# A state-space kernel on one core: two waits moved ahead of the input product, and the softplus series moved off VectorE

## Chip, core and metric

The kernel runs on one core of a Trainium2 chip. The metric is the device time of one execution in microseconds (us); lower is better. The core has TensorE (PE), VectorE (DVE), ScalarE (ACT), GpSimd (POOL) and SyncE (SP, here the queue that issues every transfer). Each engine has its own instruction stream and works in order; the streams meet only at semaphores.

## What is computed

The input has 8 images of 1024 tokens and 64 channels. Two Mamba-2 layers, six Mamba-1 layers and a mixture of 8 experts follow. For this change the state-space layer matters. For both kinds it is, per channel d of 128 and state s of 16:

```python
u, z = in_proj(x)                      # 64 -> 128 + 128
uc = silu(causal_conv4(u) + cb)
B, C, dt_raw = projections             # from x (Mamba-2) or uc (Mamba-1)
dt = softplus(dt_raw + dt_b)           # one value per channel and token
h[t] = exp(dt[t] * A) * h[t-1] + dt[t] * uc[t] * B[t]     # for each of 16 states
y[t] = sum_s h[t] * C[t] + D * uc[t]
out = (y * silu(z)) @ out_w            # Mamba-2 with an RMS norm before out_w
```

In Mamba-2 the decay is the same for all 16 states of a channel, in Mamba-1 each state has its own. Softplus is computed as relu(v) + log(1 + e) with e = exp(-|v|). The log is the smaller of two values: the ACT engine's Ln(1 + e), and a cubic series in e that is exact where e is tiny. Up to a constant the series is ((e - 0.75)^2 + rest) * e / 3.

## The kernel before

The eight layers times eight images give 64 items, in order: items 0 to 15 are Mamba-2, 16 to 63 Mamba-1. Each item is a tile of 128 channels by 1024 tokens (two halves of 512), and its scan has 16 steps, one for each state s. All engines run a `body(q, first, left)` per item q; items 2 to 9 and 22 to 61 are bodies of a hardware loop of two items, where a semaphore is compared with a value computed in registers; the others are written out with constants. In the steps s of item q the engines do, in this order:

- PE: `spread_b` for s + 1 (a selecting matmul copies row s + 1 of B to all 128 partitions, into one of two pairs of PSUM banks, `bbc`), the sum over states `sum_states` for s - 2, and then its share of `before(q + 1, s)`, the projections of the next item: z in step 0, convolution in 2 and 3, B and C in 5 and 6, step size in 7 and 8. `block_scale` (the norm's mean of item q + 2) is in step 4, the output of item q - 1 (`after`) in 9 and 11.
- DVE: `input_term` multiplies dtu by the spread B in PSUM (the "product"), and `states` runs the scan from it to `hst[s % 4]`. In steps 10 to 12 lies the series for item q + 1 in `step_size`, four half-item scalar_tensor_tensor instructions: j = 0 (add the rest, times e, in place in a PSUM bank, `qbank`) behind the scans of 10 and 11, and j = 1 (a third of it, minimum with Ln) between product and scan of 11 and 12.
- POOL: `product(q, s)`, state times row s of C, to `prod`; `gated` in 2, `block_in` in 7, `split` of B into bf16 parts in 9, dt and dtu of item q + 1 (`step`, `scaled_step`) in 10 to 12, `residual` in 13 or 15.
- ACT: the evictions of the projections with their bias (`projected`: z and convolution in 1 to 4, B and C in 6 and 7, step size as Abs and Relu in 8 and 9), SiLU (4, 5), exponent, Square and Ln for the softplus (`log_parts`: 8 to 11), and for Mamba-1 one decay exp(dt * A_s) per state (`decay`, some steps ahead by the table `ahead`; decay s also waits for scan s - 4, whose buffer it takes). Two table loads per item switch between SiLU and Ln/Exp.
- SP: in each step the broadcast of row s of C; in 5, 11, 12, 13 and 15 the other transfers of the next items.

Two PSUM banks, `pbank` and `qbank`, are shared by all projections, the series and the norms. `qbank` takes the Square of the first half in slot 8 of ACT, and that of the second half in slot 11, once DVE is through with the first.

Of the kernel before, what the change touches and what calls it, by code (L numbers as in the profile page):

```python
# [13 lines left out]
P = 128  # L14
B = 8
L = 1024
HL = 512
# [107 lines left out]
N_CONSTS = 6  # L125
# [5 lines left out]
REST = 3.0 - HALF_B ** 2  # L131
ABOVE_ONE = 1.0 + 2.0 ** -23


def build(nc, a, out):
# [15 lines left out]
    with ctx:  # L151
# [6 lines left out]
        cst = sb("cst", [P, 4])  # L158
        eps_c, one_c, half_b, eps2_c = cst[:, 0:1], cst[:, 1:2], cst[:, 2:3], cst[:, 3:4]
        gate_of = sb("gate_of", [P, E])  # L160
# [135 lines left out]
        class Scans:  # L296


            def __init__(self):
# [19 lines left out]
                self.poly_in = of("poly_in")  # L319
# [205 lines left out]
        def _(pool):  # L525
# [14 lines left out]
            nc.gpsimd.memset(cst[:, 2:3], HALF_B).then_inc(consts, 1)  # L540
# [43 lines left out]
            def scan_part():  # L584
# [37 lines left out]

                def step(m, h):

                    cols = slice(h * HL, (h + 1) * HL)
                    pool.wait_ge(ph.poly, 4 * m.n + 2 * h + 2)
# [41 lines left out]
                in_slot = 7  # L668
# [4 lines left out]
                def body(q, first, left):  # L673
                    if first:
                        split(q)
                        for h in range(2):
                            step(q, h)
                            scaled_step(q, h)
                    for s in range(NS):
                        product(q, s)  # L680
                        if not first and s == 2:
                            gated(q + -1)
                        if left > 0 and s == split_slot:
                            split(q + 1)
# [27 lines left out]
        def _(act):  # L712
# [21 lines left out]
            def scan_part():  # L734
# [14 lines left out]
                ahead = {0: (1, 2), 1: (3,), 2: (4, 5), 3: (6,)}  # L749
                ahead.update({s: (s + 2,) for s in range(5, NS - 2)})  # L750
# [12 lines left out]
                def scale(m, s):  # L763
# [8 lines left out]
                    if s == 5:  # L772
# [3 lines left out]
                    if s == 6:  # L776
# [3 lines left out]
                def projected(m, s):  # L780

                    w, col = wpre[m.par], COLS[m.kind]
                    if s in (1, 2, 3, 4):
                        h, z = (s - 1) % 2, s < 3
                        act.wait_ge(ph.pre_mm, U * m.n + s)
                        if s == 1:
# [3 lines left out]
                    if s in (6, 7):  # L790
                        h = s - 6
# [12 lines left out]
                    if s in (8, 9):  # L804
                        h = s - 8
# [3 lines left out]
                        if s == 8:  # L809
# [6 lines left out]
                def silus(m, s):  # L816

                    if s == 4:
# [3 lines left out]
                    if s == 5:  # L822
                        wait(act, ph.yz, m.n - 1)
                    if s in (4, 5):
                        nc.scalar.activation(us[m.par][:, s - 4, :], raw[:, s - 4, :], ACT.Silu).then_inc(ph.us, 1)
                    if s == 7 and not m.m1:
# [4 lines left out]
                def tables(m, s):  # L831

                    if s == 3:
                        act.preload_act_table_set(SILU)
                    if s == (5 if m.m1 else 8):
                        act.preload_act_table_set(LN_EXP)

                def log_parts(m, s):

                    if s in (8, 9):  # L840
# [702 lines left out]
```

## Time and profile before

| | us |
|---|---|
| median of three runs | 4191.46 (4189.44 to 4191.90) |
| profiled execution, own time | 4188.81 |
| its span | 4187.0 |
| granted TensorE clock, mean | 0.97 of full speed |
| DVE busy | 3867.8 (92%) |
| PE busy | 3476.5 (83%) |
| POOL busy | 3141.4 (75%) |
| ACT busy | 2243.8 (54%) |

The span runs from the first to the last instruction of the profiled execution. Loads and preparation take about the first 60 us, the first item's head goes up to 91 us, the scans up to about 3810 us, and the experts take the rest. A busy share counts only the time in which an instruction of that engine is at work; waits are not in it. In rows of the timeline the idle time before an instruction is in brackets, with what ended it; neighbours on DVE, ACT and POOL can overlap a little, since an instruction's duration reaches to the arrival of its last result.

### The profile page before, as it was taken

How to read it: one execution, taken by the hardware profiler on the slowest of the kernel's cores; microseconds unless marked ns; L12 is line 12 of the kernel's file. 1: busy time of each engine (PE TensorE's matmuls, PEld its weight loads, DVE VectorE, ACT ScalarE, POOL GpSimd, SP SyncE). 2: the span in 40 equal slices, each digit the busy share in tenths (PEclk: the TensorE clock that was granted, in tenths of full speed). 3: DMA queues.
4: the chain of work that ended last, by engine and by line, in shares of the span. 5: the costliest groups of instructions: out<-in, count | busy, mean ns of one | idle time of the engine just before them, and what ended most of it. 6: DMA issues, size and time to landing. Idle time of an engine off the chain costs nothing. (4 is left out here: it accounts for less than half of the span.)

```text
span 4187.0 us, 39891 instructions
## 1 busy us (share of the span) xinstructions
PE 3476.5 (83%) x9265; PEld 1354.0 (32%) x9424; DVE 3867.8 (92%) x2838; ACT 2243.8 (54%) x2692; POOL 3141.4 (75%) x1786
## 2 busy tenths in 40 slices
PE   3888888888888888888888888888888888886888
PEld 1333333333333333333333333333333333332222
DVE  3999999999999999999999999999999999996555
ACT  2333333345666655566555665556655566554665
POOL 3888888888888888888888888888888888883000
PEclk9999999999999999999999999999999999998999
DMA  5555455555555545555455554555545554542332
GB/s 153 169 173 173 166 168 178 180 180 176 171 172 169 171 162 168 167 169 169 164 165 168 171 168 161 169 168 166 169 163 171 165 170 167 166 157 97 116 114 90
DMA packets 250058, 677.96 MB, mean 162 GB/s; under 512 B 55840, under 2 KB 74016, under 8 KB 249856
## 3 DMA queue, kind: packets, MB, share of 16 engines
q1 hardware_dynamic: 249984, 677.10, 49.6%
q8 instruction: 31, 0.51, 0.0%
q14 instruction: 43, 0.35, 0.0%
HBM read 620.69 MB, written 22.74 MB: 154 GB/s over the span
## 5 line engine op out<-in xcount | busy, mean ns | idle before, releaser
L603 POOL TENSOR_TENSOR prod<-hst,c_sb 128x1024 f32<-128x1024 f32 x1024 | 2416.3, 2360 | 606.2 <-DVE hst L1343 583.3
L1343 DVE TENSOR_TENSOR_SCAN hst<-dA,psum 128x1024 f32<-128x1024 f32 x1024 | 2340.1, 2285 | 83.5 <-DVE psum L1332 24.4
L1051 PE MATMUL psum<-prod,ident 128*128 128x512 f32 x4096 | 1993.3, 610 | 1.7 <-POOL prod L603 1.7
L1332 DVE TENSOR_TENSOR psum<-dtu,psum 128x1024 f32<-128x1024 f32 x1024 | 1236.9, 1208 | 3.0 <-POOL dtu L639 3.0
L745 ACT ACTIVATE dA<-dt,wpost 128x1024 f32<-128x1024 f32 x768 | 872.3, 1143 | 416.3 <-DVE hst L1343 408.2
L1041 PE MATMUL psum<-bcp,select 128*128 128x512 bf16 x1889 | 594.2, 390 | 587.9 <-DVE hst L1343 571.1
L1051 PEld LDWEIGHTS psum<-prod,ident 128*128 128x128 f32 x4096 | 799.3, 195 | 668.5 <-issue 519.1
L1041 PEld LDWEIGHTS psum<-bcp,select 128*128 128x128 bf16 x2048 | 140.2, 98 | 1365.3 <-DVE hst L1343 1258.9
L1071 PE MATMUL psum<-xin,wpre 128*128 128x512 f32 (+1 forms) x960 | 394.8, 615 | 25.6 <-DMA xin<-R 23.2
L789 ACT ACTIVATE raw<-psum 128x512 f32<-128x512 f32 x128 | 75.9, 594 | 458.2 <-PE psum L1071 458.2
L1454 DVE TENSOR_TENSOR hid<-hid,gbc 128x1024 f32<-128x1024 f32 x128 | 152.7, 1221 | 117.1 <-ACT hid L992 116.9
L1071 PEld LDWEIGHTS psum<-xin,wpre 128*128 128x128 f32 (+1 forms) x960 | 146.7, 190 | 241.3 <-issue 235.7
L789 ACT ACTIVATE raw<-psum,wpre 128x512 f32<-128x512 f32 x128 | 88.0, 687 | 212.2 <-PE psum L1071 212.1
L1071 PE MATMUL psum<-us,wpre 128*128 128x512 f32 x384 | 196.1, 592 | 0.0
L992 ACT ACTIVATE hid<-psum,b 128x1024 f32<-128x1024 f32 x128 | 136.9, 1109 | 66.3 <-PE psum L1237 66.2
L630 POOL TENSOR_TENSOR dt<-raw,logs 128x512 f32<-128x512 f32 x128 | 162.1, 1267 | 1.7 <-DVE logs L1358 1.7
L639 POOL TENSOR_TENSOR dtu<-dt,us 128x512 f32<-128x512 f32 x128 | 162.5, 1270 | 0.2
L1248 PE MATMUL psum<-hid,w 128*64 128x512 f32 x512 | 134.5, 639 | 26.5 <-DVE hid L1454 26.4
L644 POOL TENSOR_TENSOR y<-y,us 128x1024 f32<-128x1024 f32 x64 | 150.8, 2356 | 3.2 <-ACT y L862 3.2
L856 ACT ACTIVATE psum<-raw,cst 128x512 f32<-128x512 f32 x64 | 44.3, 692 | 192.1 <-DVE logs L1358 192.1
L1237 PE MATMUL psum<-xn,w 64*128 64x512 f32 x512 | 133.8, 640 | 12.0 <-ACT hid L992 12.0
L813 ACT ACTIVATE raw<-psum,wpre 128x512 f32<-128x512 f32 x128 | 86.9, 679 | 103.8 <-PE psum L1071 103.7
(154 smaller groups left out, 2219.5 us busy)
## 6 DMA issues: line engine op xcount, KB each, us to landing
c_sb<-bc_rows SPq DMA_DIRECT2D x1024, 512.0 KB, 3.7
gbc<-gate_rows SPq DMA_DIRECT2D x64, 512.0 KB, 7.5
xin<-stage SPq DMA_DIRECT2D x192, 128.0 KB, 3.7
wpre<-wall_dram_m SPq DMA_DIRECT2D x48, 322.0 KB, 4.2
xin<-R SPq DMA_DIRECT2D x64, 128.0 KB, 3.6
bc_rows<-rows SPq DMA_DIRECT2D x64, 128.0 KB, 3.7
wpre<-wall_dram_m SPq DMA_DIRECT2D x16, 386.0 KB, 4.4
b_parts<-b_parts SPq DMA_DIRECT2D x64, 96.0 KB, 3.7
```

The lines of the kernel that those rows point to most:

```text
L603: nc.gpsimd.tensor_tensor(prod[g_par(s)][:], hst[s % 4][:], c_sb[s % 4][:], ALU.mult).then_inc(ph.prod, 1)
L630: nc.gpsimd.tensor_tensor(dt[m.par][:, cols], relu[:, cols], logs[:, cols], ALU.add).then_inc(ph.dt, 1)
L639: nc.gpsimd.tensor_tensor(dtu[m.par][:, cols], dt[m.par][:, cols], us[m.par][:, 0, cols], ALU.mult).then_inc(ph.dtu, 1)
L644: nc.gpsimd.tensor_tensor(y1[:], y1[:], us[m.par][:, 1, :], ALU.mult).then_inc(ph.yz, 1)
L745: nc.scalar.activation(dA[s % 4][:], dt[q.par][:], ACT.Exp, scale=wpost[q.par][:, V_A + s:V_A + s + 1]).then_inc(ph.da, 1)
L789: nc.scalar.activation(raw[:, int(z), h * HL:(h + 1) * HL], banks[h], ACT.Identity, bias=bias).then_inc(ph.pre_ev, 1)
L1041: last = nc.tensor.matmul(bbc[g_par(s)][:, h, :], select[:, s, :], bcp[q.par][:, h * HL:(h + 1) * HL], start=True, stop=True)
L1051: i = nc.tensor.matmul(ypsum[:, h, :], ident[:], prod[g_par(s)][:, h * HL:(h + 1) * HL], start=(s == 0), stop=(s == NS - 1))
L1071: i = nc.tensor.matmul(bank, lhsT[k], rhs[k], start=(k == 0), stop=(k == n - 1))
L1332: nc.vector.tensor_tensor(bbc_flat[g_par(s)], dtu[q.par][:], bbc_flat[g_par(s)], ALU.mult).then_inc(ph.dbu, 1)
L1343: nc.vector.tensor_tensor_scan(hst[s % 4][:], dA[s % 4 if q.m1 else q.par][:], bbc_flat[g_par(s)], 0.0, ALU.mult, ALU.add).then_inc(ph.sca ...
L1454: nc.vector.tensor_tensor(hid[j % 4][:], hid[j % 4][:], gbc[j // 2][:], ALU.mult).then_inc(f_hg, 1)
```

## The change

1. On DVE the waits for the decay (`ph.da`) and for POOL's product of four steps ago (`ph.prod`) go from in front of the scan to in front of the product of the same step.
2. The series leaves DVE but for its minimum. ACT takes Square of (e - 0.75) / sqrt(3) and adds the rest with an Identity, both in `absx` in SBUF, for both halves in its slots 7 and 8; POOL multiplies by e (`cubic`, slots 7 and 8); DVE takes the minimum with Ln (`log_part`, a tensor_tensor, between product and scan of steps 10 and 11). Ln of each half goes to `qbank` in ACT's slots 10 and 11, and the second waits for the first minimum.
3. Convolution, B and C, step size and the norm's mean go one step sooner on PE; both z evictions are in ACT's slot 1, and all later evictions, SiLUs, table loads, the norm's Ln and Exp and the first exponents go one slot sooner. `ahead` and POOL's `in_slot` follow.

```diff
@@ POOL
+                def cubic(m, h):
+                    cols = slice(h * HL, (h + 1) * HL)
+                    pool.wait_ge(ph.poly_in, 4 * m.n + 2 * h + 2)
+                    nc.gpsimd.tensor_tensor(absx[:, cols], absx[:, cols], expx[:, cols], ALU.mult).then_inc(ph.cubic, 1)
...
-                in_slot = 7
+                in_slot = 6
+                cubic_slots = (7, 8)
@@ ACT
-                ahead = {0: (1, 2), 1: (3,), 2: (4, 5), 3: (6,)}
-                ahead.update({s: (s + 2,) for s in range(5, NS - 2)})
+                ahead = {0: (1, 2), 1: (3, 4), 2: (5,)}
+                ahead.update({s: (s + 2,) for s in range(4, NS - 2)})
...
-                    if s in (1, 2, 3, 4):
-                        h, z = (s - 1) % 2, s < 3
+                    for u in {1: (1, 2), 2: (3,), 3: (4,)}.get(s, ()):
+                        h, z = (u - 1) % 2, u < 3
...
-                    if s in (8, 9):
-                        cols = slice((s - 8) * HL, (s - 7) * HL)
-                        act.wait_ge(ph.pre_ev, U * m.n + s - 1)
+                    if s in (7, 8):
+                        h = s - 7
+                        cols = slice(h * HL, (h + 1) * HL)
+                        act.wait_ge(ph.pre_ev, U * m.n + s)
                         nc.scalar.activation(expx[:, cols], absx[:, cols], ACT.Exp, scale=-1.0).then_inc(ph.ex, 1)
-                        if s == 8:
-                            wait(act, ph.poly, 4 * (m.n - 1) + 4)
-                            act.wait_ge(ph.ex, 2 * m.n + 1)
-                            nc.scalar.activation(qbank, expx[:, cols], ACT.Square, bias=half_b).then_inc(ph.poly_in, 1)
+                        act.wait_ge(ph.ex, 2 * m.n + h + 1)
+                        nc.scalar.activation(absx[:, cols], expx[:, cols], ACT.Square, bias=half_b, scale=SERIES).then_inc(ph.poly_in, 1)
+                        act.wait_ge(ph.poly_in, 4 * m.n + 2 * h + 1)
+                        nc.scalar.activation(absx[:, cols], absx[:, cols], ACT.Identity, bias=rest_c).then_inc(ph.poly_in, 1)
                     if s in (10, 11):
                         h = s - 10
                         cols = slice(h * HL, (h + 1) * HL)
                         act.wait_ge(ph.ex, 2 * m.n + h + 1)
-                        wait(act, ph.dt, 2 * m.n)
-                        nc.scalar.activation(logs[:, cols], expx[:, cols], ACT.Ln, bias=one_c).then_inc(ph.ln, 1)
-                        if s == 11:
-                            act.wait_ge(ph.poly, 4 * m.n + 2)
-                            nc.scalar.activation(qbank, expx[:, cols], ACT.Square, bias=half_b).then_inc(ph.poly_in, 1)
+                        act.wait_ge(ph.pre_ev, U * (m.n + 1))
+                        wait(act, ph.poly, 2 * m.n + h)
+                        nc.scalar.activation(qbank, expx[:, cols], ACT.Ln, bias=one_c).then_inc(ph.ln, 1)
@@ PE
-                    if s in (2, 3):
-                        h = s - 2
+                    if s in (1, 2):
+                        h = s - 1
                         pe.wait_ge(ph.pre_ev, U * m.n + 1 + h)
...
-                    if s in (5, 6):
-                        h = s - 5
+                    if s in (4, 5):
+                        h = s - 4
...
-                    if s in (7, 8):
-                        h, o = s - 7, COLS[m.kind]["dt"]
+                    if s in (6, 7):
+                        h, o = s - 6, COLS[m.kind]["dt"]
...
-                        if left > 1 and s == 4 and (q + 2).m1:
+                        if left > 1 and s == 3 and (q + 2).m1:
@@ DVE
                     if s == 0:
                         dve.wait_ge(ph.dtu, 2 * q.n + 2)
-                    dve.wait_ge(ph.bbc, g + 1)
-                    nc.vector.tensor_tensor(bbc_flat[g_par(s)], dtu[q.par][:], bbc_flat[g_par(s)], ALU.mult).then_inc(ph.dbu, 1)
-
-                def states(q, s):
-
-                    g = NS * q.n + s
                     if q.m1:
                         dve.wait_ge(ph.da, decays(q) + (s + 1))
                     elif s == 0:
                         dve.wait_ge(ph.da, q.n + 1)
+                    wait(dve, ph.prod, g - 3)
+                    dve.wait_ge(ph.bbc, g + 1)
+                    nc.vector.tensor_tensor(bbc_flat[g_par(s)], dtu[q.par][:], bbc_flat[g_par(s)], ALU.mult).then_inc(ph.dbu, 1)
+
+                def states(q, s):
+
+                    g = NS * q.n + s
                     dve.wait_ge(ph.dbu, g + 1)
-                    wait(dve, ph.prod, g - 3)
                     nc.vector.tensor_tensor_scan(hst[s % 4][:], dA[s % 4 if q.m1 else q.par][:], bbc_flat[g_par(s)], 0.0,
...
-                    if j == 0:
-                        dve.wait_ge(ph.ex, 2 * m.n + h + 1)
-                        dve.wait_ge(ph.poly_in, 2 * m.n + h + 1)
-                        nc.vector.scalar_tensor_tensor(out=qbank, in0=qbank, scalar=REST, in1=ex, op0=ALU.add, op1=ALU.mult).then_inc(ph.poly, 1)
-                    if j == 1:
-                        dve.wait_ge(ph.poly, 4 * m.n + 2 * h + 1)
-                        dve.wait_ge(ph.ln, 2 * m.n + h + 1)
-                        nc.vector.scalar_tensor_tensor(out=ln, in0=qbank, scalar=1.0 / 3.0, in1=ln, op0=ALU.mult, op1=ALU.min).then_inc(ph.poly, 1)
+                    dve.wait_ge(ph.cubic, 2 * m.n + h + 1)
+                    dve.wait_ge(ph.ln, 2 * m.n + h + 1)
+                    wait(dve, ph.dt, 2 * m.n)
+                    nc.vector.tensor_tensor(logs[:, cols], absx[:, cols], qbank, ALU.min).then_inc(ph.poly, 1)
...
-                mid_steps = {11: 1, 12: 3}
-                end_steps = {10: 0, 11: 2}
+                log_slots = (10, 11)
```

## Rows read from the trace of the kernel before

**Rows 1.** The page, busy time, share of the span and instructions of each engine.
```profile
PE 3476.5 (83%) x9265; PEld 1354.0 (32%) x9424; DVE 3867.8 (92%) x2838; ACT 2243.8 (54%) x2692; POOL 3141.4 (75%) x1786
```

**Rows 2.** The page's costliest groups: busy us, mean ns | idle before, releaser.
```profile
L603 POOL TENSOR_TENSOR prod<-hst,c_sb 128x1024 f32<-128x1024 f32 x1024 | 2416.3, 2360 | 606.2 <-DVE hst L1343 583.3
L1343 DVE TENSOR_TENSOR_SCAN hst<-dA,psum 128x1024 f32<-128x1024 f32 x1024 | 2340.1, 2285 | 83.5 <-DVE psum L1332 24.4
...
L1332 DVE TENSOR_TENSOR psum<-dtu,psum 128x1024 f32<-128x1024 f32 x1024 | 1236.9, 1208 | 3.0 <-POOL dtu L639 3.0
...
L1358 DVE SCALAR_TENSOR_TENSOR logs<-psum,logs 128x512 f32<-128x512 f32 x128 | 87.5, 683 | 1.8 <-ACT logs L853 1.7
L1354 DVE SCALAR_TENSOR_TENSOR psum<-psum,raw 128x512 f32<-128x512 f32 x128 | 86.2, 674 | 37.7 <-ACT psum L847 36.9 <-ACT psum L856 0.8
```

**Rows 3.** The product's line alone: duration ns minimum, median, maximum.
```profile
L1332 DVE TENSOR_TENSOR psum<-dtu,psum x1024: 1203/1206/1230, 91.0 to 3806.0; 128x1024 f32<-128x1024 f32 x171
```

**Rows 4.** Timeline of DVE in item 0, steps 1 and 4: start, duration (us).
```profile
94.58 1.21 DVE L1332 TENSOR_TENSOR psum<-dtu,psum 128x1024 f32<-128x1024 f32 x1
95.82 2.29 DVE L1343 TENSOR_TENSOR_SCAN hst<-dA,psum 128x1024 f32<-128x1024 f32 x1
98.02 1.21 DVE L1332 TENSOR_TENSOR psum<-dtu,psum 128x1024 f32<-128x1024 f32 x1
...
104.92 1.21 DVE L1332 TENSOR_TENSOR psum<-dtu,psum 128x1024 f32<-128x1024 f32 x1
106.16 2.29 DVE L1343 TENSOR_TENSOR_SCAN hst<-dA,psum 128x1024 f32<-128x1024 f32 x1
```

**Rows 5.** Timeline of DVE in a looped Mamba-1 item, steps 0, 6 and 10 to 11.
```profile
2062.71 1.21 DVE L1332 TENSOR_TENSOR psum<-dtu,psum 128x1024 f32<-128x1024 f32 x1
2064.10 2.29 DVE L1343 TENSOR_TENSOR_SCAN hst<-dA,psum 128x1024 f32<-128x1024 f32 x1 [0.19 <-DVE psum L1332]
...
2084.01 1.21 DVE L1332 TENSOR_TENSOR psum<-dtu,psum 128x1024 f32<-128x1024 f32 x1
2085.31 2.29 DVE L1343 TENSOR_TENSOR_SCAN hst<-dA,psum 128x1024 f32<-128x1024 f32 x1
...
2101.51 0.67 DVE L1354 SCALAR_TENSOR_TENSOR psum<-psum,raw 128x512 f32<-128x512 f32 x1
2102.09 1.22 DVE L1332 TENSOR_TENSOR psum<-dtu,psum 128x1024 f32<-128x1024 f32 x1
2103.22 0.68 DVE L1358 SCALAR_TENSOR_TENSOR logs<-psum,logs 128x512 f32<-128x512 f32 x1
2103.82 2.27 DVE L1343 TENSOR_TENSOR_SCAN hst<-dA,psum 128x1024 f32<-128x1024 f32 x1
```

**Rows 6.** Timeline of ACT in that item, from the first Abs to Ln.
```profile
2090.95 0.69 ACT L813 ACTIVATE raw<-psum,wpre 128x512 f32<-128x512 f32 x1 [1.66 <-PE psum L1071]
...
2092.10 1.15 ACT L745 ACTIVATE dA<-dt,wpost 128x1024 f32<-128x1024 f32 x1
2093.14 0.62 ACT L843 ACTIVATE raw<-raw 128x512 f32<-128x512 f32 x1
2093.80 0.69 ACT L847 ACTIVATE psum<-raw,cst 128x512 f32<-128x512 f32 x1
...
2098.17 0.71 ACT L853 ACTIVATE logs<-raw,cst 128x512 f32<-128x512 f32 x1
```

**Rows 7.** Timeline of PE, DVE and ACT in a Mamba-2 item, steps 9 and 10.
```profile
585.33 1.08 PE L1133 MATMUL psum<-y_sq,mean_c 128*64 128x512 f32 x4 [0.36 <-ACT raw L814]
585.96 1.21 DVE L1332 TENSOR_TENSOR psum<-dtu,psum 128x1024 f32<-128x1024 f32 x1
586.54 0.69 ACT L869 ACTIVATE grstd<-psum,cst 128x512 f32<-128x512 f32 x1 [0.59 <-PE psum L1133]
587.12 1.32 ACT L853 ACTIVATE logs<-raw,cst 128x512 f32<-128x512 f32 x2
```

**Rows 8.** Timeline of POOL ahead of item 0's first step, last instruction.
```profile
89.74 1.27 POOL L639 TENSOR_TENSOR dtu<-dt,us 128x512 f32<-128x512 f32 x1
```

More of the change, by code:

```diff
@@ L131 @@
 REST = 3.0 - HALF_B ** 2
+SERIES = 3.0 ** -0.5
 ABOVE_ONE = 1.0 + 2.0 ** -23
@@ L318, in __init__ @@
                 self.gsq, self.grs = of("gsq"), of("grs")
-                self.poly_in = of("poly_in")
+                self.poly_in, self.cubic = of("poly_in"), of("cubic")
                 self.dbu, self.scan, self.y1, self.poly, self.dt, self.dtu = (
@@ L676, in body @@
                         for h in range(2):
+                            cubic(q, h)
                             step(q, h)
@@ L682, in body @@
                             gated(q + -1)
+                        if left > 0 and s in cubic_slots:
+                            cubic(q + 1, cubic_slots.index(s))
                         if left > 0 and s == split_slot:
@@ L821, in silus @@
                         wait(act, ph.skipped, m.n - 1)
-                    if s == 5:
+                    if s == 4:
                         wait(act, ph.yz, m.n - 1)
-                    if s in (4, 5):
-                        nc.scalar.activation(us[m.par][:, s - 4, :], raw[:, s - 4, :], ACT.Silu).then_inc(ph.us, 1)
-                    if s == 7 and not m.m1:
+                    if s in (3, 4):
+                        nc.scalar.activation(us[m.par][:, s - 3, :], raw[:, s - 3, :], ACT.Silu).then_inc(ph.us, 1)
+                    if s == 6 and not m.m1:
                         act.wait_ge(ph.pre_ev, U * m.n + 6)
@@ L932, in body @@
                                 decay_all(q + 1)
-                        if left > 0 and s == 3:
+                        if left > 0 and s == 2:
                             tables(q + 1, s)
@@ L1089, in before @@
                             pe.wait_ge(ph.m_ev, m.since + 1)
-                        wait(pe, ph.poly, 4 * m.n)
+                        wait(pe, ph.poly, 2 * m.n)
                         if m.image_in(MID_MEAN + 2) is not None:
@@ L1330, in input_term @@
                         dve.wait_ge(ph.dtu, 2 * q.n + 2)
+                    if q.m1:
+                        dve.wait_ge(ph.da, decays(q) + (s + 1))
+                    elif s == 0:
+                        dve.wait_ge(ph.da, q.n + 1)
+                    wait(dve, ph.prod, g - 3)
                     dve.wait_ge(ph.bbc, g + 1)
@@ L1364, in mid_centre @@
                     nc.vector.tensor_tensor(xc[b % 2][:], xm[b % 2][:], pbank, ALU.subtract).then_inc(mid_xc, 1)
-                mid_steps = {11: 1, 12: 3}
-                end_steps = {10: 0, 11: 2}
+                log_slots = (10, 11)
                 def body(q, first, left):
                     if first:
-                        for j in range(4):
-                            step_size(q, j)
+                        for h in range(2):
+                            log_part(q, h)
                     for s in range(NS):
                         input_term(q, s)
-                        if left > 0 and s in mid_steps:
-                            step_size(q + 1, mid_steps[s])
+                        if left > 0 and s in log_slots:
+                            log_part(q + 1, log_slots.index(s))
                         states(q, s)
-                        if left > 0 and s in end_steps:
-                            step_size(q + 1, end_steps[s])
                         if s == 14 and q.image_in(MID_MEAN) is not None:
```

50 lines of the change are left out of this document (23 added, 27 removed).

## The prediction

> **What bounds the kernel now.** I read the page first, for shares [rows 1]: VectorE (DVE) is busy 92% of the span, GpSimd (POOL) 75%, TensorE (PE) 83% and ScalarE (ACT) 54%. A busy share is an average over stages, so I then read the groups [rows 2]: 1024 scans of 2285 ns and 1024 input products of 1208 ns are 3577 of DVE's 3868 us, and all idle time before them is 86.5 us. POOL's products waited 583 us in sum for DVE's scans: POOL follows. The timeline gives the beat. In a Mamba-2 item a step is 3.44 us (product 1.24 before the scan's start, scan 2.20 before the next product's start, although it lasts 2.29: back to back they overlap by 0.08) [rows 4]. Nothing but DVE's own order sets it. So the scan stage ends when DVE has no more to do, and a microsecond taken from or added to DVE in it is a microsecond of the kernel; work on the other engines is free until something they make is late for DVE.
>
> **The two removed DVE instructions.** Each item has two half-item series steps (L1354), which pass away altogether. 128 of them are busy 86.2 us [rows 2], but they overlap their neighbour: from 2101.51 to the next product at 2102.09 is 0.58 us [rows 5]. 126 of them lie inside the beat (those of item 0 lie before it): 126 x 0.58 = 73 us saved. The minimum (L1358) stays, as a tensor_tensor of the same size with one PSUM input; it takes 0.68 us there, and with another DVE instruction between product and scan the product's end is covered. I keep 0.60 for it from start to start (2103.22 to 2103.82 [rows 5]). If the new form were as short as the product per column (1208 / 1024 x 512 = 604 ns) that would give up to 10 us more; if it were as dear as the longest tensor_tensor that fits, 0.69, it would be nothing. I take the same value as now.
>
> **The two moved waits.** A scan now waits for three things: its decay (da), its own product (dbu), and POOL's old product (prod). Steps 1 to 3 of item 0 have dbu alone and the gap is 1.24 us (94.58 to 95.82); later Mamba-2 steps have dbu and prod, and the gap is 1.24 or 1.25 (104.92 to 106.16) [rows 4]. In Mamba-1 items da is there on each step: 1.30 us (2084.01 to 2085.31), and 1.39 at the start of an item (2062.71 to 2064.10) [rows 5]. None of these waits is for anything late: the decays that I followed end some microseconds ahead, and POOL's product of four steps ago long before. It is the handling of one more satisfied wait after the product's end, 0.055 us each, and 0.10 more on steps 0 to 2 of looped items. The bill in one row: idle before the scans is 83.5 us [rows 2]. With dbu alone the gap is 1.24 less the product's median 1.206 [rows 3], 0.034 us, on the 898 scans that have no minimum in front: 31 us stay. So 83.5 - 31 = 52 us is the price of the two waits where they stand. Ahead of the product they are handled while the previous scan runs 2.2 us. Bounds: 52 saved; nothing saved; or, if waits ahead of the product can't be handled during a scan, a loss (rival 3). I take 52: in the same items the first scan after a minimum has three waits and still overlaps it by 0.08 (2103.22 + 0.68 against 2103.82) [rows 5], so satisfied waits behind a running instruction are free. What is queued behind them on DVE is only the product and its scan; a product now can't start until da and prod are there, 1.24 us sooner than now.
>
> The Trainium skill speaks against this part: VectorE: DVE Perf Modes, The DRAIN you can't avoid, measured a chain of DVE instructions as no slower with a semaphore after each, and tells authors to minimise the count of operations and not of semaphores. By that the two instructions removed count and the two waits moved give nothing; the sum would lack its second term. Here the gaps of 1.24 and 1.30 differ though the work is the same.
>
> **What goes to other engines.** POOL gets two cubics of 512 columns. The nearest row is a POOL tensor_tensor of the same shape, dtu at 1.27 us [rows 8]: 2.5 us per item, against some 9 us of waiting (583 / 64 [rows 2]), and DVE's item gets only about 2 us shorter. POOL stays under its beat; lag after the busy steps 7 to 13 stays some 5 us inside the four-step reach of the hst buffers. The rule of the Trainium skill against offloading from DVE to GpSimd (SBUF — State Buffer, Who interferes with whom: an exclusive port pair, when the DVE instruction has two SBUF inputs) doesn't bite: every DVE instruction of this stage reads one of its inputs from PSUM, after the change too. The sum is the same without that sentence, since DVE's rows hold their durations beside a busy POOL [rows 3].
>
> ACT gets two Identities per item, and the second Square moves up. SP issues the same DMAs in the same slots; rows of B and C are ready a step sooner. PE has the same matmuls, a step sooner; its first conv now follows the z eviction of the same step, which holds it up by part of a microsecond, less than the reach of the next spread (due one step later).
>
> **What is late next: Ln, in Mamba-1 items.** DVE takes the minimum in step 10 now, not 11, while ACT keeps Ln in slot 10 but has more before it. Step 7 starts at 2085.31 + 2.20 = 2087.51, the first Abs 3.44 later; from there to the end of Ln (2098.17 + 0.71) is 7.93 us [rows 5, 6]. After the change Abs stands 3.44 us behind the start of step 6. Between it and Ln come one more decay (1.04), and three more of Square and Identity in half items, about 0.70 each with the wait for the one before (the Square now stands 0.66 behind its Exp and takes 0.69): 7.93 + 1.04 + 2.1 + 0.1 = 11.2. Ln is done at 3.44 + 11.2 = 14.6 us; DVE wants it four steps and a product later, 4 x 3.44 + 1.13 = 14.9. It just holds, with 0.3 us: cost 0, and 48 us for each microsecond that it's late. If each of the four new passes were 0.3 dearer it would be 0.9 late, 43 us. The decay of step 6 is the other close one (behind both SiLUs and two table loads): by the same adding up it is 1.5 us early.
>
> **In Mamba-2 items Ln is late.** There slot 10 first evicts the norm's mean (L869) and then takes Ln. The mean's matmul had waited 0.36 us for the last Relu, which is now earlier; so L869 goes from 586.54 to 586.16, Ln starts 0.58 later and ends 0.71 after that, 587.45. DVE wants it 1.13 after the step's start at 585.96, 587.09 [rows 7]. Stall about 0.4 us with the handover, in 15 items, and with one decay between (1.04) 1.4 in item 16: 7.5 us. Bounds: 0, and 15 us.
>
> **Before the first step.** Image 0 has no cover. Now the last dtu ends at 89.74 + 1.27 [rows 8]. After: the first Ln waits for both halves' evictions and Squares (about 2 us), and the second cubic stands behind the first dtu and ahead of the second minimum (1.27 + 0.7): 4 us later. Bounds 0 and 6.
>
> **Sum** against the profiled execution's own 4188.8 us (span 4187.0 and 1.8 around it): -73 - 52 + 7.5 + 4 = -113.5, 4075.3. The median of the runs shown, 4191.5, is 2.7 above that execution: 4078 us, 2.7% less.
>
> **Rivals.** (1) ACT bounds step 10: the new passes or TensorE's clock make Ln late in Mamba-1 items by 0.3 to 1.2 us. For it: 0.3 us of slack in an estimate of a dozen terms. Against: most of those intervals are the trace's. 48 x 0.3 to 1.2 = 14 to 58 us: 4092 to 4136. Chance 0.18. (2) The moved waits give nothing, or the part on steps 0 to 2 stays: +52 at most, 4130 (this is the time by the skill's rule above). Chance 0.12. (3) Slower than before: waits ahead of the product are handled only once the scan is finished. Place: every product. Price: the overlap of 0.08 lost, 0.03 of handover and up to 0.08 for the waits, 0.19 us x 1024 = 195 us against 113.5 gained: 4273. It decides from 113.5 / 1024 = 0.11 us a step. Against it: the products of step 0, with two waits, start as early as the others, and the scans with three behind a minimum do. Chance 0.05. (4) No change: some of 3 and 1 that cancel the gain, 0.03. (5) Better than forecast, Ln in time everywhere and a cheaper minimum: 4058 to 4068, 0.05. Forecast, 4068 to 4090: 0.57.
>
> **Range and chances.** 4060 to 4114 leaves out rival 3, 4 and the outer half of 1 and 2. Faster by over 0.2% (8.4 us, about what a measurement of this kernel tells from no change) 0.92, within 0.03, slower 0.05.
>
> **What would show it.** No half-item scalar_tensor_tensor on DVE; idle before the scans about 31 us instead of 83.5; the start of a product to that of its scan 1.24 in Mamba-1 items on all steps, 0 to 2 too; an item of 16 Mamba-1 steps in 56.1 us; DVE waiting for ACT's Ln before the minimum some 7 us in sum, all of it in the first 17 items. If the prediction is wrong, that last wait is much longer, or products start later than 2.20 us after their scans.

## The result: 2.7% faster, as forecast

The changed kernel takes 4077.4 us (median of four runs, 4076.8 to 4077.8) against 4191.7 us before (4189.4 to 4192.1): a ratio of 0.9728, with a 95% interval of 0.9711 to 0.9745. Forecast were 4078 us and a range of 4060 to 4114.

The first part of the page of the changed kernel, to be set beside [rows 1] (share of the span and count of instructions of each engine):

```profile
span 4075.2 us, 39757 instructions
PE 3438.7 (84%) x9424; PEld 1330.7 (33%) x9424; DVE 3795.3 (93%) x2710; ACT 2341.1 (57%) x2820; POOL 3285.2 (81%) x1915
```

DVE has 128 instructions and 72.5 us less, POOL 144 us and ACT 97 us more. The groups of the changed kernel, to be set beside [rows 2] (busy us, mean ns | idle before, releaser):

```profile
L606 POOL TENSOR_TENSOR prod<-hst,c_sb 128x1024 f32<-128x1024 f32 x1024 | 2408.6, 2357 | 346.7 <-DVE hst L1355 287.2
L1355 DVE TENSOR_TENSOR_SCAN hst<-dA,psum 128x1024 f32<-128x1024 f32 x1024 | 2340.9, 2286 | 31.1
...
L1349 DVE TENSOR_TENSOR psum<-dtu,psum 128x1024 f32<-128x1024 f32 x1024 | 1236.3, 1207 | 2.7 <-POOL dtu L648 2.7
...
L630 POOL TENSOR_TENSOR raw<-raw 128x512 f32<-128x512 f32 x128 | 163.5, 1277 | 0.0
```

The reader is to see three things. Scans and products last what they did. The idle time before the scans is 31.1 us where it was 83.5. The cubic on POOL (L630) takes 1.28 us. The minimum in its new form, from the groups of DVE:

```profile
L1364 DVE TENSOR_TENSOR logs<-raw,psum 128x512 f32<-128x512 f32 x128 | 87.3, 682 | 50.9 <-ACT psum L868 41.7 <-issue 5.3 <-POOL raw L630 3.9
```

Of its 50.9 us of idle time most lie before item 0; the 5.3 us called issue are the wait for Ln in items 1 to 16. DVE's timeline in a looped Mamba-1 item, its step 0 and then step 10, where [rows 5] had 1.39 from product to scan at step 0:

```profile
2013.83 1.21 DVE L1349 TENSOR_TENSOR psum<-dtu,psum 128x1024 f32<-128x1024 f32 x1
2015.07 2.29 DVE L1355 TENSOR_TENSOR_SCAN hst<-dA,psum 128x1024 f32<-128x1024 f32 x1
...
2048.28 1.21 DVE L1349 TENSOR_TENSOR psum<-dtu,psum 128x1024 f32<-128x1024 f32 x1
2049.44 0.69 DVE L1364 TENSOR_TENSOR logs<-raw,psum 128x512 f32<-128x512 f32 x1
2050.05 2.28 DVE L1355 TENSOR_TENSOR_SCAN hst<-dA,psum 128x1024 f32<-128x1024 f32 x1
2052.24 1.21 DVE L1349 TENSOR_TENSOR psum<-dtu,psum 128x1024 f32<-128x1024 f32 x1
```

From product to scan it is 1.24 us now, on every step without a minimum. An item takes 56.11 us, against 58.31 before.

### The profile page after: what moved, and what is told of

Its sections match the earlier page's. It is cut to its first block, busy times and chain, and to the rows that moved or that the text cites. A ratio compares the mean times of both kernels' runs of the same rounds, so it can differ in the third digit from the quotient of the medians.

```text
span 4075.2 us, 39757 instructions
## 1 busy us (share of the span) xinstructions
PE 3438.7 (84%) x9424; PEld 1330.7 (33%) x9424; DVE 3795.3 (93%) x2710; ACT 2341.1 (57%) x2820; POOL 3285.2 (81%) x1915
## 4 chain that ended last, share of the span: by engine, by line
PE 29%; DVE 26%; issue 24%; ACT 17%; POOL 1%; DMA 1%; SPq 1%; ACTq 1%; DVEq 0%; POOLq 0%
DVE psum L1349 14%; PE psum L1063 13%; DVE hst L1355 9%; PE psum L1083 7%; ACT dA L758 6%; PE psum L1053 3%; ACT psum L868 2%; PE psum L1260 2%; PE psum L1249 2%; ACT raw L859 2%; ACT raw L827 1%; ACT raw L857 1%; DVE hid L1457 1%; ACT y L874 1%; PE psum L1138 1%
## 5 line engine op out<-in xcount | busy, mean ns | idle before, releaser
L1355 DVE TENSOR_TENSOR_SCAN hst<-dA,psum 128x1024 f32<-128x1024 f32 x1024 | 2340.9, 2286 | 31.1
L1063 PE MATMUL psum<-prod,ident 128*128 128x512 f32 x4096 | 1938.3, 596 | 21.0 <-ACT y L874 19.3
L1053 PE MATMUL psum<-bcp,select 128*128 128x512 bf16 x2048 | 617.6, 383 | 499.7 <-DVE hst L1355 477.3
L1063 PEld LDWEIGHTS psum<-prod,ident 128*128 128x128 f32 x4096 | 769.1, 190 | 690.6 <-issue 533.5
L838 ACT ACTIVATE us<-raw 128x1024 f32<-128x1024 f32 x128 | 135.1, 1057 | 94.7 <-POOL y L653 89.4
L630 POOL TENSOR_TENSOR raw<-raw 128x512 f32<-128x512 f32 x128 | 163.5, 1277 | 0.0
L802 ACT ACTIVATE raw<-psum,wpre 128x512 f32<-128x512 f32 x128 | 88.2, 689 | 90.7 <-PE psum L1083 90.7
```

The costliest lines, as they stand in the source:

```text
L630: nc.gpsimd.tensor_tensor(absx[:, cols], absx[:, cols], expx[:, cols], ALU.mult).then_inc(ph.cubic, 1)
L1053: last = nc.tensor.matmul(bbc[g_par(s)][:, h, :], select[:, s, :], bcp[q.par][:, h * HL:(h + 1) * HL], start=True, stop=True)
L1063: i = nc.tensor.matmul(ypsum[:, h, :], ident[:], prod[g_par(s)][:, h * HL:(h + 1) * HL], start=(s == 0), stop=(s == NS - 1))
L1355: nc.vector.tensor_tensor_scan(hst[s % 4][:], dA[s % 4 if q.m1 else q.par][:], bbc_flat[g_par(s)], 0.0, ALU.mult, ALU.add).then_inc(ph.sca ...
```

## The experiments

Times are medians. The kernel before took 4191.1, 4191.0 and 4190.4 us in the three groups of runs. "Issue" in a row means that the engine waited for nothing that the profile names; where a semaphore releases DVE in step 10, that is often what stands there.

### 1. The waits back in front of the scan

```diff
 def input_term(q, s):
-    if q.m1:
-        dve.wait_ge(ph.da, decays(q) + (s + 1))
-    elif s == 0:
-        dve.wait_ge(ph.da, q.n + 1)
-    wait(dve, ph.prod, g - 3)
     dve.wait_ge(ph.bbc, g + 1)
 def states(q, s):
+    if q.m1:
+        dve.wait_ge(ph.da, decays(q) + (s + 1))
+    elif s == 0:
+        dve.wait_ge(ph.da, q.n + 1)
     dve.wait_ge(ph.dbu, g + 1)
+    wait(dve, ph.prod, g - 3)
```

> The changed kernel with the two waits back between product and scan, in the old order (decay, own product, POOL's product). Forecast's theory: what is handled after the product's end costs 0.055 us in each Mamba-1 step and 0.15 at steps 0 to 2 of looped items; idle before the scans goes from 31 back to about 83 us and the time from 4077.4 to 4129. Rival (satisfied waits cost nothing on VectorE): 4077 and idle 31.

Measured: 4125.5 us (4124.4 to 4125.9), 48 more than the changed kernel; ratio to before 0.9843 (0.9826 to 0.9859). Idle time before the scans is 83.9 us again, 52.8 more. That the time grew by less has two parts in this trace: with longer steps Ln is in time again in the looped Mamba-1 items (1.71 us from product to scan in step 10, 1.76 in the changed kernel), which gives 2.2 us back, and what follows the last scan took 377.1 us in this execution against 379.1. The second has nothing to do with the waits: in these 14 kernels that part lies between 376.3 and 379.7 us, so that differences of 2 or 3 us between two single executions carry little.

### 2. The product's own wait last

Three waits in front of the scan too, in the order da, prod, dbu: `dve.wait_ge(ph.dbu, g + 1)` stands below `wait(dve, ph.prod, g - 3)`. All else is as in 1.

> As e1, but the wait for the own product stands last of the three, still between product and scan. If the price is paid by what stands behind the wait for the product in DVE's stream (one more wait, or the register arithmetic for its count), the others are now handled during the product's 1.2 us and the time is that of the changed kernel, 4077, with idle before the scans of 31 us. If the price is for the number of waits between product and scan, it is that of e1, 4129. In between, around 4115, if only the arithmetic of steps 0 to 2 is hidden.

Measured: 4149.8 us (4147.8 to 4151.4), ratio 0.9900 (0.9884 to 0.9917). Neither theory said so. The order of the same three waits costs 24 us. The groups of this kernel:

```profile
L1355 DVE TENSOR_TENSOR_SCAN hst<-dA,psum 128x1024 f32<-128x1024 f32 x1024 | 2340.8, 2286 | 108.8
```

With the product's own wait last, the gap is 1.31 us in Mamba-2 and 1.34 in Mamba-1 items, against 1.24 and 1.30 with it ahead of prod. The trace shows where the own wait stands. In these traces a scan itself carries one wait; the others stand in front of it as separate instructions of DVE's sequencer (DVEq). In this kernel the own wait (L1354) is such an instruction:

```profile
L1354 DVEq EVENT_SEMAPHORE  x1021: 21/50/50, 96.0 to 3766.7; - x171
```

The scan then starts 0.103 us after the product's end (334 scans), or 0.132 where the instruction waits for prod too (561). In experiment 1 and in the kernel before, the Mamba-1 scans carry the wait for da or prod, and the own wait is in front too: 0.090 us, and 0.191 where a register instruction follows it (steps 0 to 2 of looped items). But 189 Mamba-2 scans in each of those two kernels carry the own wait themselves and start after 0.035 us although prod is also waited for, and after 0.035 us start all 898 scans without a minimum of the changed kernel. So the price isn't one per wait: it is paid where the own wait isn't on the scan itself.

### 3. The kernel before, with the waits moved and nothing else

The diff is the reverse of that of 1, on the kernel before.

> The kernel before with the two waits moved ahead of the product and nothing else. Forecast's theory: the two parts add up; 4191.7 - 52 = 4140 us, idle before the scans 31 us, so that the series and the shift account for the remaining 62 us. Rival: the waits' gain needs the new schedule, 4170 or more.

Measured: 4136.8 us (4136.1 to 4137.6), ratio 0.9871 (0.9854 to 0.9887): 54 us less. Idle time before the scans is 31.2 us. So the waits are worth 54 us alone and 48 as the last piece; the rest of the change is worth 59 us on top of them. The two halves of the forecast add up.

### 4. Ln in SBUF, so that the minimum reads two SBUF tensors

```diff
-nc.scalar.activation(qbank, expx[:, cols], ACT.Ln, bias=one_c).then_inc(ph.ln, 1)
+wait(act, ph.dt, 2 * m.n)
+nc.scalar.activation(logs[:, cols], expx[:, cols], ACT.Ln, bias=one_c).then_inc(ph.ln, 1)
...
-nc.vector.tensor_tensor(logs[:, cols], absx[:, cols], qbank, ALU.min).then_inc(ph.poly, 1)
+nc.vector.tensor_tensor(logs[:, cols], absx[:, cols], logs[:, cols], ALU.min).then_inc(ph.poly, 1)
```

> The changed kernel with Ln written to logs in SBUF, so that DVE's minimum reads two SBUF tensors instead of one. If VectorE and GpSimd lock each other out of a shared port pair in that case, the minimum stands still until POOL's running instruction has ended or POOL's instruction until the minimum has: if DVE is the one that waits, a mean of 1 us for each of 126, some 100 us more (4170 to 4200) or minima of 1 to 3 us; if POOL is the one, POOL's instructions there grow by up to 0.6 us and the time stays at 4077 to 4080. If there is no such lock both keep their durations, 4077.

Measured: 4250.0 us (4247.0 to 4252.0), ratio 1.0142 (1.0125 to 1.0159): slower than the kernel before. The minimum in the groups of this kernel:

```profile
L1365 DVE TENSOR_TENSOR logs<-raw,logs 128x512 f32<-128x512 f32 x128 | 258.8, 2022 | 51.7 <-ACT logs L869 42.1 <-issue 5.7 <-POOL raw L630 3.9
```

The same arithmetic on the same 512 columns takes 2022 ns in place of 682, between 693 and 2747 for single ones. 171.5 us more of busy time are 172.6 us more of kernel. All 126 minima behind item 0's start beside a running POOL multiply, and each ends 0.55 to 0.78 us after it, about the length of a minimum. POOL's step-size addition, behind the second minimum, takes up to 1.72 us in place of 1.28. By this, SBUF — State Buffer, Who interferes with whom, in the Trainium skill holds here: DVE with two SBUF inputs and GpSimd exclude each other. That one input lies in PSUM makes the offload to POOL pay.

### 5. Ln first in its step on ACT

```diff
+                        if left > 0 and s == 10:
+                            log_last(q + 1, s)
                         if not first and not after.m1:
```

`log_last` holds the two lines of Ln taken from `log_parts`; in step 10 it now stands ahead of the eviction of the norm's mean (Mamba-2) and of the decay.

> The changed kernel with ScalarE's Ln of the first half as the first thing of its slot 10, ahead of the norm's mean (Mamba-2) and of that slot's decay (Mamba-1). If the stalls ahead of the minimum are Ln standing behind those two, they go: 15 items x 0.35, item 16 with 1.37 and 40 looped Mamba-1 items x 0.055 are about 9 us, 4068. If Ln is late because of what is before slot 10 (Square, Identity, TensorE's step-size projection), nothing goes in the Mamba-2 items and 4075 to 4077 stay.

Measured: 4067.1 us (4066.6 to 4067.8), ratio 0.9705 (0.9689 to 0.9721), 10 less than the changed kernel. The minimum in the groups:

```profile
L1371 DVE TENSOR_TENSOR logs<-raw,psum 128x512 f32<-128x512 f32 x128 | 86.7, 678 | 46.5 <-ACT psum L870 42.6 <-POOL raw L630 3.9
```

The 46.5 us are those ahead of item 0. In all items the gap with a minimum is 1.71 us, so Ln's lateness was the whole of what DVE waited for in the loop.

### 6. One more decay-sized pass on ACT

```diff
+if q.m1 and s == 9:
+    nc.scalar.activation(spare[:], dt[q.par][:], ACT.Exp, scale=-1.0)
```

The pass computes something that nothing reads.

> The changed kernel with one more exponent of 1024 columns (1.04 us, its result is not used) in ScalarE's slot 9 in every Mamba-1 item. Forecast's slack theory with what the trace after showed (Ln just late in looped Mamba-1 items): each of 47 items waits the whole 1.04 us more in front of the minimum, 49 us, 4126. Rival: ScalarE, busy 57% of the span, has room for 1 us per item and the time stays within 5 us of 4077.

Measured: 4120.6 us (4119.3 to 4122.3), ratio 0.9831 (0.9815 to 0.9848), 43 more than the changed kernel. The gap from product to scan in step 10 is 2.72 us in the looped Mamba-1 items (median), 1.01 late, and the minimum's idle time of the kind issue is 48.6 us. So the price of rival 1 was right, and the slack behind which it stood is nil.

### 7. Twice the cubic's work on POOL

```diff
+def pool_extra(s):
+    cols = slice((s - 7) * HL, (s - 6) * HL)
+    nc.gpsimd.tensor_tensor(spare[:, cols], w1[:, 0:2, :]..., w1[:, 2:4, :]..., ALU.mult)
...
 if left > 0 and s in cubic_slots:
     cubic(q + 1, cubic_slots.index(s))
+    pool_extra(s)
```

Its result is read by nothing; w1 is a weight of the last stage.

> The changed kernel with each cubic on GpSimd followed by another multiply of the same size on unused data, 2.5 us of GpSimd more per item. Forecast's theory: GpSimd has 5.4 us of idle per item (346.7 / 64) and four steps of reach, so the time stays within 4 us of 4077 and GpSimd's idle falls by about 160 us. Rival: GpSimd's burst in steps 7 to 13 is what DVE is about to wait for; then 50 us or more.

Measured: 4187.1 us (4182.9 to 4189.5), ratio 0.9990 (0.9980 to 0.9999): 110 us more, the whole gain gone, where my theory had said at most 4. What DVE waited for in this kernel (us in total, times, longest):

```profile
DVE hid L1464 <- ACT hid L1011: 118.9, 43, 5.8
DVE psum L1356 <- PE psum L1060: 53.4, 61, 2.2
DVE logs L1371 <- POOL raw L631: 48.7, 44, 3.9
```

The first line belongs to the experts' stage and was there before. The second is new: DVE's product waits for PE's spread of B, on 61 occasions. The third is the cubic, late for the minimum; 3.9 of it lie before item 0, as before. So about half of the loss comes by way of PE and nearly half by way of the cubic directly.

### 8. Nothing one step sooner

The changed kernel with its third part taken back: projections, evictions, table loads and `ahead` in their old steps, Square and Identity in 8 and 9, cubics in 8 and 9, minimum in 11 and 12. The core of the diff:

```diff
-in_slot = 6
-cubic_slots = (7, 8)
+in_slot = 7
+cubic_slots = (8, 9)
...
-log_slots = (10, 11)
+log_slots = (11, 12)
```

> The changed kernel without its third part: projections, evictions, SiLUs, tables and block_in in the slots of before, Square and Identity in ScalarE's slots 8 and 9, cubic in GpSimd's 8 and 9, minimum in steps 11 and 12. Waits and series as changed. If the shift by a step buys nothing by itself and costs the stalls before the minimum, this is 9 us faster than the changed kernel, 4068: one decay fewer stands between Abs and Ln and the norm's mean no longer ahead of it. If the shift is needed because dt and dtu come too late otherwise, DVE waits for dtu at step 0: 4080 to 4200.

Measured: 4085.1 us (4080.4 to 4085.5), ratio 0.9744 (0.9728 to 0.9760). Ln is in time, as expected, but the time is 8 us longer and not 9 shorter; DVE waits 13.6 us, on 27 occasions, for PE's spread of B. The timeline around one such wait, PE first, from step 13 of an item to step 0 of the next (the wait in brackets, with its releaser):

```profile
2064.07 0.60 PE L1053 MATMUL psum<-bcp,select 128*128 128x512 bf16 x2 [1.12 <-DVE hst L1355]
2065.52 3.35 PE L1063 MATMUL psum<-prod,ident 128*128 128x512 f32 x4 [0.84 <-POOL prod L606]
2068.66 2.25 PE L1073 MATMUL psum<-us,wpost 128*128 128x512 f32 x4
2070.76 0.59 PE L1053 MATMUL psum<-bcp,select 128*128 128x512 bf16 x2
```

and DVE in the same kernel:

```profile
2068.62 2.29 DVE L1355 TENSOR_TENSOR_SCAN hst<-dA,psum 128x1024 f32<-128x1024 f32 x1
2071.39 1.23 DVE L1349 TENSOR_TENSOR psum<-dtu,psum 128x1024 f32<-128x1024 f32 x1 [0.48 <-PE psum L1053]
```

PE stands idle 0.84 us for POOL's product. Its sum over states, four matmuls, then takes 3.35 us, where the same four take 1.88 elsewhere; the mean granted clock of 2065.5 to 2069.0 is 0.57 of full speed, near the lower level of 1.2 GHz, and 1.00 before. Behind the sum stand the skip term's matmuls (L1073, 2.25 us), and only behind these the spread of B for the next step. That is the chain: POOL late, PE idle and then slow, the spread late, DVE waits. In the next item the same idle time of 0.84 us is not followed by a lower clock (2122.15, the four take 1.98, clock 1.00), and there DVE doesn't wait. This holds throughout: at each of the 63 changes of item PE stands idle 0.69 to 1.67 us for POOL's product; in 27, every other one in the Mamba-1 loop, the granted clock fell behind it to 1.2 GHz for a while, and in these 27 and no others is the product of step 0 late, by 0.59 us on average. So POOL's lateness alone was absorbed here; with the fallen clock it reached DVE. What decides whether the clock falls is open.

### 9 and 10. One more POOL multiply in step 4, or in step 8

Both stand on the version of experiment 5, and differ in one number. POOL's timeline in the changed kernel gave the two places. It waits 0.90 and 1.09 us ahead of the products of steps 5 and 6; from the product of step 6 on, at 2038.11, it has no idle time until the product of step 0 of the next item, at 2073.70:

```profile
2029.09 4.68 POOL L606 TENSOR_TENSOR prod<-hst,c_sb 128x1024 f32<-128x1024 f32 x2
2034.66 2.36 POOL L606 TENSOR_TENSOR prod<-hst,c_sb 128x1024 f32<-128x1024 f32 x1 [0.90 <-DVE hst L1355]
2038.11 2.36 POOL L606 TENSOR_TENSOR prod<-hst,c_sb 128x1024 f32<-128x1024 f32 x1 [1.09 <-DVE hst L1355]
2040.43 1.28 POOL L613 TENSOR_TENSOR stage<-R,rstd 128x512 f32<-128x512 f32 x1
```

```diff
+def pool_extra():
+    nc.gpsimd.tensor_tensor(spare[:], w1[:, 0:2, :]..., w1[:, 2:4, :]..., ALU.mult)
...
+if left > 0 and s == 4:      # 8 in the other kernel
+    pool_extra()
```

> The version with Ln first (4067.1), with one more GpSimd multiply of 128x512 on unused data (about 1.26 us) in step 4 of each of 63 items. Theory A (GpSimd's lateness counts only in the stretch from step 6 of one item to step 0 of the next, in which it is not idle; the 0.9 and 1.1 us of idle time ahead of the products of steps 5 and 6 absorb it): 4067 to 4070. Theory B (what counts is GpSimd's total work, whichever step it stands in): as much as the same operation costs in step 8. Theory C (the forecast's four-step reach, with which two more of them were hidden): no change here and none in step 8.

> The same one multiply of 1.26 us, in step 8 of each of 63 items, in the middle of the stretch in which GpSimd is never idle. Two of them cost 110 us, 1.77 us an item of 2.5 us added, so some 0.75 us an item was free. Theory A (a stretch without idle time): 1.26 less 0.75 is 0.5 us an item, 32 us, so 4099, between 4085 and 4110. Theory B (total work): the same as with the operation in step 4. Theory C (four-step reach): 4067.

Measured: in step 4, 4069.3 us (4067.4 to 4071.6), ratio 0.9713 (0.9698 to 0.9728), 2 more than without it; in step 8, 4105.9 us (4103.0 to 4107.2), ratio 0.9798 (0.9783 to 0.9813), 39 more. The same 63 multiplies cost next to nothing in one step and half of their length in the other, so theory A holds, and the total of POOL's work is not what counts. In the groups of PE, the sum over states with the extra multiply in step 4:

```profile
L1077 PE MATMUL psum<-prod,ident 128*128 128x512 f32 x4096 | 1939.5, 596 | 42.1 <-POOL prod L607 21.4 <-ACT y L883 19.8
```

and with it in step 8:

```profile
L1077 PE MATMUL psum<-prod,ident 128*128 128x512 f32 x4096 | 1976.4, 605 | 127.2 <-POOL prod L607 123.7 <-ACT y L883 2.2
```

In the changed kernel PE waits 1.6 us in all for POOL's products there, with nothing sooner (experiment 8) 74, with two multiplies more (7) 187. The chain again, in the kernel with the multiply in step 8:

```profile
1449.18 2.36 POOL L607 TENSOR_TENSOR prod<-hst,c_sb 128x1024 f32<-128x1024 f32 x1
...
1451.59 3.20 PE L1077 MATMUL psum<-prod,ident 128*128 128x512 f32 x4 [1.14 <-POOL prod L607]
...
1454.59 2.40 PE L1087 MATMUL psum<-us,wpost 128*128 128x512 f32 x4
...
1456.83 0.59 PE L1067 MATMUL psum<-bcp,select 128*128 128x512 bf16 x2
...
1457.46 1.23 DVE L1363 TENSOR_TENSOR psum<-dtu,psum 128x1024 f32<-128x1024 f32 x1 [0.78 <-PE psum L1067]
```

DVE's product of step 0 of the next item starts 3.07 us after the scan's start there (1454.39), 0.87 more than the beat. Step 0 is late in 23 items, 20.0 us in sum, and in 20 of them the clock had fallen. In 31 items step 4 loses some 0.3 us, 9.9 in sum, behind POOL's gate, at full clock: there PE has waited for a late product, 0.44 us, before the spread.

### 11. The skip term earlier on PE

On the kernel of experiment 8:

```diff
-if s == 14:
+if s == 5:
     skip(q)
```

> The version without the shift of one step (4085.1, in which the product of step 0 of every other item waits 0.57 us for TensorE's spread of B), with one change: TensorE does the two matmuls of the skip term (1.9 us) in step 5 rather than in step 14, where they stand between GpSimd's late product and that spread of B. Theory A (the lateness reaches VectorE through TensorE's queue: late product, its sum, the skip matmuls, then the spread): the waits at step 0, 27 of 13.6 us in sum and some 17 us of longer periods, go, so 4068 to 4072. Theory D (the lateness comes through the state buffers or through the B rows' transfer): no change, 4085.

Measured: 4130.6 us (4128.7 to 4131.4), ratio 0.9857 (0.9842 to 0.9872), 45 us more than experiment 8. Both theories missed the time. The waits aimed at went: DVE waits 2.9 us, on 8 occasions, for the spread, in place of 13.6 on 27. But another came, larger. POOL's timeline there, steps 4 to 6:

```profile
2112.07 2.35 POOL L606 TENSOR_TENSOR prod<-hst,c_sb 128x1024 f32<-128x1024 f32 x1 [0.71 <-PE psum L1063]
2115.10 2.35 POOL L606 TENSOR_TENSOR prod<-hst,c_sb 128x1024 f32<-128x1024 f32 x1 [0.68 <-PE psum L1063]
2119.82 2.36 POOL L606 TENSOR_TENSOR prod<-hst,c_sb 128x1024 f32<-128x1024 f32 x1 [2.37 <-PE psum L1063]
```

A POOL product waits until PE has summed the one two steps before, whose buffer it takes. The skip's 1.9 us in step 5 hold that sum up, POOL stands 2.37 us and enters its full stretch so much later, and DVE's minimum in step 11 comes 1.0 us late in the looped Mamba-1 items (2.72 us from product to scan), for its cubic and Ln. So the test supports the route through PE's queue only by the waits that went, and the place where the skip stands was no free choice.

### 12. Both cubics first, ahead of item 0

On the version of experiment 5, in POOL's part for the first item:

```diff
 for h in range(2):
     cubic(q, h)
+for h in range(2):
     step(q, h)
     scaled_step(q, h)
```

> The version with Ln first, and both cubic multiplies of item 0 put ahead of its first step-size addition on GpSimd, so that the second half's cubic no longer stands behind the two operations that wait for the first minimum. In the head of the changed kernel the second minimum starts at 92.32, 3.94 us after the first ends, behind a cubic that starts at 91.02; the order by hand should start that cubic at about 88.9. Theory (the head is on the path that sets the end): 2.1 us less, 4065.0. Rival (the head is covered by something else, such as the step-size and input multiplies behind it): no change, 4067.1.

Measured: 4064.7 us (4062.7 to 4065.6), ratio 0.9699 (0.9686 to 0.9712); the spans of the profiled executions are 4062.9 and 4065.1. The second minimum starts 1.59 us after the first and no longer 4.63, and the first product at 92.50 instead of 95.61. The gain of 2 us in the kernel's time is near what two executions differ by, so it is the earlier start that shows the effect. This version has the lowest median of all, 126 us below the kernel before and 13 below the changed one.

## Why the prediction was right, and which steps of it missed

**The two removed instructions, and the minimum.** Right. The half-item series is gone, 126 times 0.58 us. The minimum in its new form is 0.02 us cheaper from start to start (the gap with it is 1.71 us, 1.73 before), some 2.4 us in sum; the forecast had taken it as equal, with 10 and 0 as bounds.

**The two moved waits.** Right: 52.4 us less idle time before the scans, 52 predicted; 1.24 us from product to scan everywhere, steps 0 to 2 included. Experiments 1 and 3 undo it and do it alone, with 48 and 54 us. Rival 2 fell. For scans with several waits, what VectorE: DVE Perf Modes in the Trainium skill says of semaphores (The DRAIN you can't avoid) doesn't hold in this kernel; the skill's rule would have given 4130. Rival 3 fell too: products start 2.20 us after their scans, with up to four waits ahead of them. What the forecast had wrong is the reason: it took the price as one per extra wait handled after the product's end. The traces of experiments 1 and 2 show no price for prod's wait on 189 Mamba-2 scans, and 0.05 to 0.16 us wherever the own wait had left the scan for an instruction in front of it. The moved waits pay because the own wait is then the only one, and on the scan.

**Ln in Mamba-2 items.** Right: 0.33 to 0.41 us late in items 1 to 15, 5.5 us in sum, and 1.37 in item 16; predicted were 0.4 and 1.4. (Two slips in that sum change nothing: 0.36 before 586.54 is 586.18, not 586.16, and 15 x 0.4 + 1.4 is 7.4, not 7.5.) ACT and DVE of the changed kernel in one such item, to be set beside [rows 7]:

```profile
186.26 1.21 DVE L1349 TENSOR_TENSOR psum<-dtu,psum 128x1024 f32<-128x1024 f32 x1
186.33 0.69 ACT L881 ACTIVATE grstd<-psum,cst 128x512 f32<-128x512 f32 x1 [1.42 <-PE psum L1145]
186.92 0.68 ACT L868 ACTIVATE psum<-raw,cst 128x512 f32<-128x512 f32 x1
187.69 0.69 DVE L1364 TENSOR_TENSOR logs<-raw,psum 128x512 f32<-128x512 f32 x1 [0.22 <-issue]
```

**Ln in Mamba-1 items.** Missed by a little: 0.3 us of slack predicted, 0.05 us of lateness measured, 2.2 us in 40 items. The sum for ACT's stretch was right: from the start of Abs to the end of Ln it is 11.20 us in the looped items, 11.2 in the forecast. The error is ahead of it and behind it. Abs starts 3.65 us behind the start of step 6 (2034.50 in this item), not 3.44, because PE's step-size projection ends later; and 0.09 us from the end of Ln to the minimum had no entry in this sum:

```profile
2034.50 1.21 DVE L1349 TENSOR_TENSOR psum<-dtu,psum 128x1024 f32<-128x1024 f32 x1
2038.15 0.69 ACT L826 ACTIVATE raw<-psum,wpre 128x512 f32<-128x512 f32 x1 [0.64 <-PE psum L1083]
2048.68 0.67 ACT L868 ACTIVATE psum<-raw,cst 128x512 f32<-128x512 f32 x1
```

Experiment 6 cost 43 us for 0.98 us more of lateness in each of 47 items; the forecast had 48 us for each microsecond. Rival 1 was near: 0.3 us more of ACT's work would have cost some 13 us, an estimate from that.

**Before the first step.** 4 us predicted, 4.7 measured (first product at 91.04 and 95.73); in the other kernels with the same head it starts between 94.5 and 96.4. Experiment 12, with 92.50, shows that 2 to 3 of them were only the order of POOL's instructions.

**POOL.** Here the reasoning failed; that its price of nothing came out right was luck. The step reads "POOL stays under its beat; lag after the busy steps 7 to 13 stays some 5 us inside the four-step reach of the hst buffers". The mean says so, and the 9 us of waiting per item that it rests on are real, but they lie in other steps. From step 6 of an item to step 0 of the next POOL has no idle time, and its reach isn't that of the state buffers: PE's queue puts the sum of an earlier product ahead of each spread, so that a late product delays DVE by way of PE, and sooner, above all where PE's clock falls behind such a wait; and the cubic itself comes late for the minimum (experiment 7). The changed kernel sits just in front of that edge (1.6 us of PE's waiting). 1.26 us more per item cost 39 us, 2.5 us 110. A second thing follows: the shift one step sooner, to which the forecast gave no value, and whose only entry was the wait for Ln, buys time by starting POOL's full stretch early. Without it POOL still waits ahead of the product of step 7 (1.09 us, at 2042.50 in experiment 8), and its full stretch starts there, a step later. Without it, and with Ln in time, it is 4085 us (experiment 8), with it and Ln in time 4067 (experiment 5).

**The sum.** From the trace: -73 (instructions) - 2.4 (minimum) - 52.4 (waits) + 9.1 (Ln) + 4.7 (start) is -114.0; the spans differ by 4187.0 - 4075.2 = 111.8. Of the 2.2 us between them 1.7 lie behind the last scan (377.4 us before, 379.1 after), where the change does nothing; 0.5 aren't placed.

## What to carry to other kernels

Where one engine runs without a gap, look at the start-to-start times of its pairs: waits long satisfied, put on an instruction that also waits for the one just ahead, cost 0.05 to 0.16 us each time here, and nothing when they stand one instruction earlier, behind one that is still running; a thousand such places were 52 us. Work moved to an engine with idle time is free only in the stretches where that time lies: read the engine's timeline over one period, find where it never waits, and put new work outside it. And before the slack of an engine is set by a buffer's depth, look for the third engine whose queue carries its results past other work.

## What the runs showed of the hardware

- Satisfied waits beside the wait for the instruction just ahead: from the product's end to the scan's start 0.035 us where the scan carries its own product's wait (898 scans of the changed kernel), 0.090 and 0.191 where that wait is a separate sequencer instruction in front (the kernel before and experiment 1), 0.103 and 0.132 with it last of several (experiment 2).
- A DVE minimum of 512 columns beside a busy GpSimd: 682 ns with one input in PSUM, 2022 ns on average with both in SBUF (experiment 4).
- TensorE's clock after idle time: at 2065.5 us in experiment 8 and 1451.6 in experiment 10, after 0.84 and 1.14 us of idle time ahead of the sum and short matmuls before that, the 3.5 us that followed were granted 0.57 and 0.59 of full speed, and four matmuls took 3.35 and 3.20 us in place of 1.88. In experiment 8 this came in 27 of 63 changes of item with idle times from 0.69 to 1.67 us, and GpSimd's small lateness reached VectorE in these 27 alone. What decides is open.
